# Identity products on TensorE ahead of the first unit and in 20 waits of the first and last units

**Profiler page.** One profiled execution on the slowest core, in us unless ns is written; L12 is line 12 of the kernel. 1 busy time (PEld: TensorE's weight loads), 2 busy tenths in 40 slices (PEclk: granted clock), 3 DMA queues, 4 the chain that ended last, 5 costly groups with the idle time before them and its releaser, 6 DMA issues.

```text
span 1115.1 us, 24156 instructions
## 1 busy us (share of the span) xinstructions
PE 1033.9 (93%) x7936; PEld 988.3 (89%) x7936; DVE 748.3 (67%) x3192; ACT 839.3 (75%) x2539; POOL 748.1 (67%) x1010
## 2 busy tenths in 40 slices
PE   2679999999999999999999999999999999999863
PEld 2578999999999999999999999999999999999862
DVE  3776776667777766677777766777777666776531
ACT  2467787887877778878777788787777887777652
POOL 2465778667677776676777766766777766677652
PEclk9889999999999999999999999999999999999995
DMA  6200000001001100000000110000000000000000
GB/s 198 81 20 20 20 30 29 21 20 30 10 30 29 30 29 30 20 29 11 30 30 29 30 30 20 29 11 30 30 29 30 30 19 21 21 11 11 11 10 19
DMA packets 40413, 32.61 MB, mean 29 GB/s; under 512 B 2528, under 2 KB 40032, under 8 KB 40160
## 3 DMA queue, kind: packets, MB, share of 16 engines
q1 hardware_dynamic: 39712, 30.55, 8.7%
q10 hardware_dynamic: 576, 0.52, 0.2%
HBM read 22.68 MB, written 8.39 MB: 28 GB/s over the span
## 4 chain that ended last, share of the span: by engine, by line
PE 82%; ACT 6%; POOL 6%; DVE 4%; issue 2%; DMA 1%; SPq 0%; ACTq 0%; DVEq 0%; POOLq 0%
PE bank_c L680 25%; PE bank_d L856 16%; PE bank_b L680 14%; PE bank_d L680 10%; PE bank_a L680 7%; PE bank_c L811 3%; ACT p_t L1108 1%; PE bank_c L673 1%; PE bank_d L896 1%; PE bank_c L824 1%; ACT elu L1131 1%; POOL h_l L489 1%; PE bank_b L697 1%; POOL elu L510 1%; POOL o_l L500 1%
## 5 line engine op out<-in xcount | busy, mean ns | idle before, releaser
L1088 ACT COPY proj<-bank_c 128x344 f32<-128x344 f32 x192 | 86.5, 450 | 127.7 <-PE bank_c L680 127.5
L489 POOL TENSOR_TENSOR h_l<-h_s,h_h 128x512 fp32r<-128x512 f32 x128 | 161.5, 1292 | 5.1 <-ACT h_h L1120 5.1
L680 PE MATMUL bank_c<-p_t,proj 128*128 128x128 f32 x1024 | 139.2, 281 | 12.3 <-ACT p_t L1108 10.5
L680 PEld LDWEIGHTS bank_c<-p_t,proj 128*128 128x128 f32 x1024 | 124.0, 191 | 23.6 <-ACT p_t L1108 16.5
L1512 DVE SCALAR_TENSOR_TENSOR h_s<-elu,bank_c 128x512 f32<-128x512 f32 x128 | 87.8, 686 | 63.8 <-POOL elu L510 63.8
L483 POOL TENSOR_TENSOR p<-p,rsum 128x512 f32<-128x512 f32 x64 | 66.7, 1042 | 92.9 <-DVE rsum L1505 92.9
L428 POOL TENSOR_TENSOR norm_rstd<-norm_var_eps,half_c 128x2 f32<-128x2 f32 x160 | 110.4, 696 | 6.3
L856 PE MATMUL bank_d<-wo_h,h_l 128*128 128x258 f32 x512 | 106.2, 289 | 1.0 <-DVE norm_y L1547 0.9
L510 POOL TENSOR_SCALAR elu<-elu 128x512 f32<-128x512 f32 x128 | 79.5, 622 | 35.7 <-ACT elu L1113 35.5
L856 PE MATMUL bank_d<-wo_l,h_h 128*128 128x258 f32 x512 | 102.7, 282 | 0.0
L856 PE MATMUL bank_d<-wo_h,h_h 128*128 128x258 f32 x512 | 102.6, 282 | 0.0
(11 more groups left out here) (181 smaller groups left out, 3291.8 us busy)
## 6 DMA issues: line engine op xcount, KB each, us to landing
xt_s<-x_t_in_dram SPq DMA_DIRECT2D x64, 128.0 KB, 2.3
x<-x_in_dram SPq DMA_DIRECT2D x32, 256.0 KB, 2.7
out_dram<-result SPq DMA_DIRECT2D x32, 256.0 KB, 2.4
wh_stage<-wh_in_dram SPq DMA_DIRECT2D x4, 256.0 KB, 3.7
proj<-ah_in_dram SPq DMA_DIRECT2D x1, 1024.0 KB, 7.4
h_s<-wo_in_dram SPq DMA_DIRECT2D x1, 1024.0 KB, 7.2
p_t<-ff_in_dram SPq DMA_DIRECT2D x2, 256.0 KB, 7.0
p<-w_t_in_dram SPq DMA_DIRECT2D x1, 512.0 KB, 4.4
```

Source lines behind the costliest of these rows:

```text
L489: pool.tensor_tensor(h_l[:, h, :, :, :], h_s[:, h, :, :, :], h_h[:, h, :, :, :].bitcast(F32), ALU.subtract).then_inc(h_lo, 1)
L680: last = nc.tensor.matmul(dst, left, right, start=(k == 0), stop=(k == len(pairs) - 1 and not open_end))
L1088: nc.scalar.copy(proj3[:, b, third * FILL:(third + 1) * FILL], bank_c1[:, 0:FILL]).then_inc(head_proj_kept, 1)
```

**Starting point.**

| | us |
|---|---|
| median of 3 runs | 1116.02 (1114.41 to 1116.51) |
| profiled execution | 1116.94, span 1115.1 |
| TensorE busy | 1033.9 (93%) |
| ScalarE, VectorE, GpSimd busy | 839.3, 748.3, 748.1 |
| chain that ended last | TensorE 82%, ScalarE 6%, GpSimd 6%, VectorE 4% |

**Task.**

```python
x = _layernorm(x + _L0_gnn_ref(x, adj, W, a_src, a_dst))       # attention, slope 0.2
x = _layernorm(x + _L1_gnn_ref(x, adj, W, a))                  # attention to 128 features, concatenated with h
x = _layernorm(x + _L2_gnn_ref(x, adj, W, b))                  # deg * (x Wi + b) + adj (x Wj)
x = _layernorm(x + _L3_gnn_ref(x, adj, W_heads, a_heads, W_out, a_out,
                               w1, b1, w2, b2, gamma, beta))   # 4 heads, ELU, output attention, ELU, feed-forward, norm
# attention, in L0 (L1 and L3 alike):
Wh = x @ W
logits = leaky_relu(Wh @ a_src [:, None] + Wh @ a_dst [None, :]); logits[adj == 0] = -inf
out = softmax(logits) @ Wh
```

**Modification.**

`spare` multiplies the 128x128 identity by itself, float32, a given number of times, into 128 columns of a PSUM bank that holds nothing at that point: bank_d0 in front of the first units' steps, bank_b0 in front of the last units' steps. It has no wait of its own and nothing reads its result. `FIRST_SPARE` = 34 of them run as soon as the identity is made, ahead of the first turn. `unit(n, lag, ...)` runs a step only in the turn in which unit n is at that lag; 20 such lines, with 133 products in all, put `spare` in front of steps of units 0 to 3, 30 and 31. No other engine's program is changed.

```diff
+    def unit(self, n, lag, step, *which):
+        if self.t - lag == n:
+            self.at(lag, step, *which)
...
+FIRST_SPARE = 34
...
+            def spare(s, count, dst):
+                for _ in range(count):
+                    nc.tensor.matmul(dst[:, 0:P], ident[:, :], ident[:, :], start=True, stop=True)
...
                 u.main(8, d_turn)
+                u.unit(30, 8, spare, 7, bank_b0)
+                u.unit(31, 8, spare, 10, bank_b0)
                 u.late(8, d_turn)
...
+                u.unit(0, 7, spare, 3, bank_d0)
                 u.early(7, c_mix, 0)
...
                 u.main(5, b_project)
+                u.unit(0, 5, spare, 3, bank_d0)
+                u.unit(1, 5, spare, 13, bank_d0)
                 u.early(5, b_project)
...
                 u.late(4, a_turn)
+                u.unit(31, 7, spare, 2, bank_b0)
                 u.late(7, c_mix, 0)
+                u.unit(0, 4, spare, 8, bank_d0)
                 u.early(4, a_turn)
...
+                u.unit(30, 8, spare, 3, bank_b0)
+                u.unit(31, 8, spare, 15, bank_b0)
                 u.late(8, d_ff1)
...
+                u.unit(0, 4, spare, 2, bank_d0)
                 u.early(4, a_mix)
+                u.unit(30, 8, spare, 6, bank_b0)
+                u.unit(31, 8, spare, 11, bank_b0)
                 u.at(8, d_ff2)
+                u.unit(0, 5, spare, 3, bank_d0)
                 u.early(5, b_turn)
...
+                u.unit(1, 3, spare, 17, bank_d0)
+                u.unit(2, 3, spare, 14, bank_d0)
+                u.unit(3, 3, spare, 7, bank_d0)
                 u.early(3, a_project)
...
+                u.unit(31, 7, spare, 3, bank_b0)
                 u.late(7, d_project, 1)
...
+                u.unit(0, 5, spare, 2, bank_d0)
                 u.early(5, b_convolve, 0)
...
+                u.unit(0, 3, spare, 2, bank_d0)
+                u.unit(1, 3, spare, 2, bank_d0)
                 u.early(3, a_scores)
...
             pe.wait_ge(made, 5)
+            spare(None, FIRST_SPARE, bank_d0)
             run_turns(turn)
```

**After the run.** The edit saved 1.0% of the run time.

The changed kernel takes 1103.79 us (median of 5 runs, 1103.38 to 1105.54) against 1116.02 us before (5 runs, 1114.41 to 1116.85). The ratio is 0.9897, 95% interval 0.9882 to 0.9911: 12.2 us faster. The profiled execution spans 1102.0 us, 13.1 us less than the 1115.1 us of before; its mean granted clock is 0.998 instead of 0.981.

What follows compares the result with a forecast made beforehand. It took the middle as bound by TensorE at full clock, both ends by a chain of waits through all engines. 5.9 us at the front plus 3.6 us at the end, 9.5 us in all, gave 1106.5 us, range 1102.5 to 1111 us.

Steps and rivals of the forecast that it cites:

- The first 34 us are at the low clock too: Start of the kernel: before 34 us TensorE's clock is low despite a recorded 1.00; mixing products 2.08 against 1.13 us.
- The blocks about fit into the waits: Front: first 34 identity products need 8.5 to 17 us in 11 us; the next 17 need 4.2 us in 4.36 us.
- 3.6 us at the end: End of the kernel: 1.66, 2.94 and 3.8 us of products become about 4.8 us, 3.6 us less.
- I take 40% off the front's 9.8 us: Front: 5.8 plus about 4 us cut to 5.9 us, since loads and weight preparation on other engines are not shortened.
- the full term: Front before the 40% cut: 5.8 us less up to 34 us, about 4 us from 42 to 53 and 60 to 73 us.
- The strongest way to the slower side: Front: idle gaps keep the clock low, identity products take 0.5 us each and overrun; about 1125 us; chance of slower 0.04.

**Why the prediction was right, and which step was not.**

**The outcome and its main cause.** The kernel got 12.2 us faster (1116.02 to 1103.79 us), inside the forecast range of 1102.5 to 1111 us and 2.7 us below the forecast 1106.5 us. The cause is TensorE's clock at the two ends. There it fell to 0.50 of full (1.2 instead of 2.4 GHz) while the engine waited, and the short products on the chain took up to 1.8 times as long (the first unit's mixing products 2.08 against 1.13 us). The identity products in those waits hold it up: 1.13 us for the same products, and a clock of 1.00 from 1080 to 1090 us. The control is the kernel with the same 167 products in the same places, shrunk to one row and one column: 1116.92 us against 1117.37 us for the kernel before in that session, and a clock of 0.50 from 1090 to 1100 us. So it is not the number of instructions that counts but the work that they give the array. The Trainium skill, page "TensorE: Matmul & The Clock Gate", section "What's actually happening", says that the slow clock is the default and that activity lifts it; this case's traces agree.

**"The first 34 us are at the low clock too", though the record said 1.00: right.** The mixing products there took 2.08 us against 1.13 us later and after the change. In the kernel with the first 34 products alone the clock is recorded earlier, and 0.50 stands beside the same long durations (0.77 and 0.63 us a pair). A recorded 1.00 ahead of the first change of the clock is no evidence; the duration of a known product is. The Trainium skill, page "TensorE: Matmul & The Clock Gate", section "Seeing it yourself", warns that the events of the clock in a trace have been seen to be unreliable. Here too record and durations disagree before 34 us; whether an event is wrong or missing there is not shown.

**"The blocks about fit into the waits": right.** The 34 products ahead of the first unit took 10.77 us and ended at 12.39 us, 0.09 us before the first projection began; the 17 ahead of the second projection took 3.96 us and left 0.57 us idle. At the end, the waits of 2.98, 4.11 and 2.92 us became 0.74, 0.76 and 0.47 us behind the blocks of 10, 15 and 11.

**"3.6 us at the end": right, measured 3.4 us.** From the last unit's transposes of its weights to the end it took 26.40 us before and 23.04 us after. The three blocks of the last unit did it alone: 22.99 us. The five other blocks near the end had no share in these 3.4 us. They are not idle weight in every execution, though: with the three alone the clock also fell to 0.50 behind a wait of unit 30 that one of the five would fill, which cost 0.9 us; the profiled execution of before did not show this fall.

**"I take 40% off the front's 9.8 us": this term was mis-sized.** I held back 3.9 us for loads and for the preparation of weights on the other engines. The traces show 9.0 us gained ahead of 90 us: 5.27 us up to the third projection of stage a, for which the full term had 5.8 us, and 3.74 us from there on, for which it had 4. So 0.8 us is missing, not 3.9 us. Some of it is where I had put it. VectorE's weight columns now stand on the chain with 1.21 and 1.47 us around 28 us, where TensorE's stage-b projection of 2.07 us was. But no load stands on the chain behind the first projection, up to 90 us, and the chain through the other engines moved forward almost whole. That is so, I take it, because it starts from TensorE's own earlier results. Part of the 9.0 us may belong to the profiled execution of before rather than to the change: with an identical front another kernel reached the same point 2.9 us earlier (86.67 us), and the kernel with the tiny products 1.8 us earlier (87.82 us); in both the clock rose and fell at other moments. The gain at that point is therefore 6.1 to 9.0 us by the fronts that were seen, above my 5.9 us in every case. The medians, 12.2 us less 3.4 us at the end, leave 8.8 us for all that lies ahead of it. That includes the middle and the falls of the clock in the last units, so the front's own share within 6.1 to 9.0 us stays open.

**The strongest way to the slower side, cold identity products that overrun their waits: did not happen, even where it was invited.** With the first 34 taken out, the clock rose by about 16 us under the first projection and the small blocks behind it, the 17 products took the same 3.96 us, and the kernel took 1105.18 us, not to be told from the whole change. The idle gaps that are left in the front (the longest 1.30 us) did not lower it.

**Open: the 0.7 us in the middle.** From unit 1's transposes for stage c to the last transposes of weights of stage d it took 999.09 us before and 998.36 us after. Two other kernels fall on the same values: 998.40 us without the first 34, 999.07 us with the first 34 alone. The kernel with the last three blocks alone took 1000.84 us, and 2.3 us of that are the two falls of its clock near 1036 and 1064 us. The 0.7 us arise ahead of the last unit's transposes for stage c (956.28 against 955.55 us from unit 1's), where no kernel has an identity product. TensorE's waits for one release of ScalarE, its longest in total there, are alike: 7.5 us before (140 to 1030 us) and 7.6 us after (131 to 1020 us). I put the difference down to the execution, which no run separates further.

**What to carry to other kernels.**

Where a chain of short steps goes through several engines, at the start or at the end of a kernel, compare the duration of one known product there with its duration in the middle; if it is longer, work without a result in TensorE's waits buys the difference back. Size each block by the wait (17 products took 3.96 us at the high clock, 0.23 us each, against waits of 2 to 4 us here) so that it ends before the release, and make the products full: one row and one column did nothing, and no size between was tried. Look at more than one execution before you call a stretch one that holds the clock without help, and don't expect one warm-up at the start to last: alone it gave 3.5 us of 12. Blocks in the waits raised the clock without one at the start as well.

**What was not expected of the hardware.**

- The first 34 products ran for some 6 us at the low rate: 11 instructions in each of the windows 2 to 4 and 4 to 6 us, 13 from 6 to 8 us, 21 from 8 to 10 us. In the kernel with these alone the same 68 instructions took 9.38 instead of 10.77 us, so when the rate rises differs between executions. The Trainium skill, page "TensorE: Matmul & The Clock Gate", section "What's actually happening", calls the number of slow products at a kernel's start run-variable; these two runs agree.
- While the clock moves freely, an unchanged front of 90 us varies: its end came at 89.61 us in the kernel before and at 86.67 us in the kernel that was changed at the end alone. Comparing single profiles of such a stretch can mislead by 3 us.
- The length of an idle gap alone did not decide whether the clock fell. In the kernel with the last unit's three blocks alone it fell behind gaps of 1.24 and 0.68 us that ended at 1034.3 and 1035.6 us; in the kernel before, the same two gaps (1.24 and 0.67 us, ended at 1037.8 and 1039.1 us) left it at 1.00.
